# Cross attention in a fused block: which iteration does which job, when small loads are issued, and how the queries reach SBUF

### What is the reference?

```python
q = _split_heads(Q @ WQ_w.T + WQ_b)          # Q: (8, 64, 512), normalised x
k = _split_heads(K @ WK_w.T + WK_b)          # K = V = context: (8, 1601, 512)
v = _split_heads(V @ WV_w.T + WV_b)
scores = jnp.einsum('bhqd,bhkd->bhqk', q, k) / jnp.sqrt(jnp.float32(D_K))
scores = jnp.where(mask == 0, jnp.float32(1e-09), scores)
attn = jax.nn.softmax(scores, axis=-1)
out = jnp.einsum('bhqk,bhkd->bhqd', attn, v)
```

### What does the change do?

The stores of `qT` leave the first stage. The first batch's queries are copied from `qT` to `q_raw` within SBUF; four stores to a scratch of another layout follow the mask's load, and the first key job that overwrites `qT` waits for them on ScalarE. A later batch's queries come by one load instead of four. Small loads are issued in iteration 5 instead of 3, the fourth context load in iteration 3 instead of 4. The context splits go to the ends of iterations 2 to 5, and jobs are dealt anew, their number unchanged.

```diff
@@ query_stage, sync engine
-                for c in range(NK):
-                    sp.wait_ge(q_ready, c + 1)
-                    sp.dma_start(io["qT"][:, c, :], qT[:, c, :]).then_inc(keep["q_out"], 16)
-
@@ iteration
-def iteration(p, jobs, early=(), middle=(), start=False):
+def iteration(p, jobs, early=(), middle=(), late=(), start=False):
...
-            + list(middle) + list(jobs[2:3]) + [("H", p)] + list(jobs[3:]) + product)
+            + list(middle) + list(jobs[2:3]) + [("H", p)] + list(jobs[3:]) + list(late) + product)
@@ batch_steps
-               + iteration(0, keys_of(0, 0, 1) + keys_of(1, 2) + values_of(0) + keys_of(1, 3) + values_of(1, 2, 3, 4), start=True)
-               + iteration(1, values_of(5, 6, 7, 8, 9, 10, 11, 12), start=True))
+               + iteration(0, keys_of(0, 0, 1) + keys_of(1, 2) + values_of(0) + keys_of(1, 3) + values_of(1, 2, 3, 4, 5), start=True)
+               + iteration(1, values_of(6, 7, 8, 9, 10, 11, 12) + keys_of(1, 0), start=True))
     else:
-        out = (iteration(0, keys_of(1, 2) + values_of(8) + keys_of(1, 3) + values_of(9))
-               + iteration(1, values_of(10, 11, 12)))
+        out = (iteration(0, keys_of(1, 2) + values_of(9) + keys_of(1, 3) + values_of(10))
+               + iteration(1, values_of(11, 12) + keys_of(1, 0)))
     if not more:
-        for p, (c, j) in enumerate(((1, 0), (2, 2), (2, 0), (3, 2)), 2):
-            out += iteration(p, keys_of(c, j, j + 1))
+        out += iteration(2, keys_of(1, 1) + keys_of(2, 2)) + iteration(3, keys_of(2, 3, 0)) + iteration(4, keys_of(2, 1) + keys_of(3, 2))
+        out += iteration(5, keys_of(3, 3))
...
-    out += iteration(2, keys_of(1, 0, 1) + keys_of(2, 0, 1))
-    out += iteration(3, keys_of(2, 2, 3) + keys_of(3, 2, 3), middle=[("C", 0)])
-    out += iteration(4, values_of(0, 1, 2, mark="'"), middle=[("C", 1)])
-    out += iteration(5, values_of(3, 4, 5, mark="'"), middle=[("C", 2)])
-    out += iteration(6, keys_of(0, 0, 1, 2, mark="'") + values_of(6, mark="'"), early=[("C", 3)])
-    out += iteration(7, keys_of(3, 0, mark="'") + keys_of(0, 3, mark="'") + keys_of(3, 1, mark="'") + values_of(7, mark="'"),
+    out += iteration(2, keys_of(1, 1) + keys_of(2, 0, 1, 2), late=[("C", 0)])
+    out += iteration(3, keys_of(2, 3) + keys_of(3, 2, 3) + values_of(0, mark="'"), late=[("C", 1)])
+    out += iteration(4, values_of(1, 2, 3, mark="'"), late=[("C", 2)])
+    out += iteration(5, values_of(4, 5, 6, mark="'"), late=[("C", 3)])
+    out += iteration(6, keys_of(0, 0, 1, 2, mark="'") + values_of(7, mark="'"))
+    out += iteration(7, keys_of(3, 0, mark="'") + keys_of(0, 3, mark="'") + keys_of(3, 1, mark="'") + values_of(8, mark="'"),
                      early=[("Q",)], middle=[("A",)])
@@ cross_attention, sync engine
                 def small(b):
-                    for odd in range(2):
-                        for rows in range(2):
-                            sp.dma_start(q_raw[rows * S:(rows + 1) * S, odd], io["qT"][odd * S:(odd + 1) * S, :, bass.ds(b * S, S)]).then_inc(q_in, 16)
+                    sp.dma_start(q_raw[:], io["qT"][:, :, :, b * S:(b + 1) * S]).then_inc(q_in, 16)
...
-                        sp.wait_ge(keep["q_out"], 16 * NK)
-                        small(0)
+                        for odd in range(2):
+                            for rows in range(2):
+                                sp.dma_start(q_raw[rows * S:(rows + 1) * S, odd], keep["qT"][odd * S:(odd + 1) * S, :, 0:S]).then_inc(q_in, 16)
                         mask(0)
+                        for odd in range(2):
+                            for rows in range(2):
+                                sp.dma_start(io["qT"][rows * S:(rows + 1) * S, odd, :, :],
+                                             keep["qT"][odd * S:(odd + 1) * S, :, :]).then_inc(keep["q_out"], 16)
...
                         if p == SLOTS and a.more:
+                            sp.wait_ge(ctx_ready[0], b + 2)
+                            load_context(sp, io, keep, b + 1, NC - 1, 0)
+                        if p == 4 and not a.first:
+                            sp.wait_ge(out_stored, 16 * b)
+                            sp.sem_inc(out_free, 1)
+                        if p == 5 and a.more:
+                            if a.first:
+                                sp.wait_ge(keep["q_out"], 64)
                             sp.wait_ge(q_ready, b + 1)
                             small(b + 1)
                             sp.wait_ge(mask_ready, b + 1)
                             mask(b + 1)
-                        if p == 4:
-                            if not a.first:
-                                sp.wait_ge(out_stored, 16 * b)
-                                sp.sem_inc(out_free, 1)
-                            if a.more:
-                                sp.wait_ge(ctx_ready[0], b + 2)
-                                load_context(sp, io, keep, b + 1, NC - 1, 0)
@@ cross_attention, scalar engine
-                    act.wait_ge(q_in, 64 * b + 64)
+                    act.wait_ge(q_in, 16 * b + 64)
...
+                        if a.first and s == ("K", 0, 0):
+                            act.wait_ge(keep["q_out"], 64)
@@ kernel
-    io["qT"] = nc.dram_tensor("scratch_qT", (P, NK, T), F32, kind="Internal").ap()
+    io["qT"] = nc.dram_tensor("scratch_qT", (P, 2, NK, T), F32, kind="Internal").ap()
```

### What does the profiler show before the change?

The page is one execution under the profiler, slowest core; times in us unless marked ns, Lnnn a source line. Parts: engine busy times, 40 slices in busy tenths (PEclk is TensorE's granted clock), DMA queues, the critical chain, the costliest instruction groups (busy, mean ns, idle before and its releaser), DMA issues. The chain is left out here.

```text
span 1368.4 us, 25060 instructions
## 1 busy us (share of the span) xinstructions
PE 1180.1 (86%) x10506; PEld 743.0 (54%) x10506; DVE 927.8 (68%) x1475; ACT 847.7 (62%) x999; POOL 73.5 (5%) x41
## 2 busy tenths in 40 slices
PE   5899998998999989989899738887466799999995
PEld 2445554554555545545555424564244778888883
DVE  5346766766667667666666615666576989999982
ACT  3436767767667667766776721913144678888872
POOL 0000000000000000000000000012011011111110
PEclk9999999999999999999999958998787899999998
DMA  6326566576575664665754562080124599999982
GB/s 230 101 62 144 88 142 123 98 140 127 101 161 98 130 141 87 149 127 97 160 99 80 109 190 92 22 195 1 39 93 170 204 352 361 369 359 366 366 289 46
DMA packets 305840, 215.76 MB, mean 158 GB/s; under 512 B 238000, under 2 KB 264240, under 8 KB 305584
## 3 DMA queue, kind: packets, MB, share of 16 engines
q1 hardware_dynamic: 303424, 208.92, 57.5%
q0 software_dynamic: 2304, 5.24, 2.0%
HBM read 148.08 MB, written 12.58 MB: 117 GB/s over the span
## 5 line engine op out<-in xcount | busy, mean ns | idle before, releaser
L690 PE MATMUL x_ring<-wv_s,ctx_s 128*128 128x512 f16 (+1 forms) x1248 | 280.6, 382 | 1.8 <-DVE qT L583 1.8
L690 PE MATMUL x_ring<-ctx_s,wk_s 128*128 128x402 f16 x1536 | 270.9, 335 | 4.3 <-DVE ctx_s L124 2.8
L1654 DVE SCALAR_TENSOR_TENSOR e_w<-e_raw,e_w 128x2048 f16<-128x2048 f32 x90 | 204.2, 2287 | 27.4 <-ACT e_w L1650 27.4
L690 PEld LDWEIGHTS x_ring<-ctx_s,wk_s 128*128 128x128 f16 x1536 | 147.0, 98 | 125.7 <-issue 17.2
L690 PEld LDWEIGHTS x_ring<-wv_s,ctx_s 128*128 128x128 f16 (+1 forms) x1248 | 121.7, 99 | 153.0 <-issue 10.6
L1650 ACT ACTIVATE e_w<-e_raw 128x2048 f16<-128x2048 f32 x90 | 169.4, 1902 | 0.0
L1862 PE MATMUL e_ps<-e_outT,e_w 128*128 128x128 f16 x2880 | 163.6, 220 | 2.6 <-DVE e_w L1654 1.4
L1862 PEld LDWEIGHTS e_ps<-e_outT,e_w 128*128 128x128 f16 x2880 | 161.5, 98 | 3.2 <-DVE e_w L1654 1.6
L507 ACT ACTIVATE x_v<-x_ring 128x512 f16<-128x512 f32 (+1 forms) x104 | 61.8, 595 | 111.4 <-PE x_ring L690 111.4
L583 DVE SCALAR_TENSOR_TENSOR x_prob_s<-x_prob,x_prob_s 128x1601 f16<-128x1601 f32 x64 | 116.7, 1823 | 16.2 <-ACT x_prob_s L533 16.1
L583 DVE SCALAR_TENSOR_TENSOR x_v<-x_ring,x_v 128x512 f16<-128x512 f32 (+1 forms) x104 | 71.8, 690 | 81.4 <-ACT x_v L507 80.7
(11 more groups left out here) (256 smaller groups left out, 1395.6 us busy)
## 6 DMA issues: line engine op xcount, KB each, us to landing
e_raw<-in_w SPq DMA_DIRECT2D x90, 1024.0 KB, 7.9
ctx_raw<-in_ctxT SPq DMA_DIRECT2D x32, 804.0 KB, 6.0
x_mask_raw<-in_mask SPq DMA_DIRECT2D x16, 400.2 KB, 5.4
x_q_raw<-scratch_qT SPq DMA_DIRECT2D x32, 64.0 KB, 2.6
x_probT<-x_prob_s SPq DMA_TRANSPOSE x128, 4.0
scratch_q_rel<-p_x SPq DMA_DIRECT2D x8, 256.0 KB, 3.7
scratch_q_rel<-p_attnT SPq DMA_DIRECT2D x8, 256.0 KB, 4.6
q_rel<-scratch_q_rel SPq DMA_DIRECT2D x4, 512.0 KB, 7.2
```

What stands on the lines that cost most here:

```text
L690: last = nc.tensor.matmul(out, a(i), b(j), start=(start and n == 0), stop=(stop and n == 2))
L1654: self.nc.vector.scalar_tensor_tensor(out=self.part(n, 1), in0=self.raw[:, n % RAW], scalar=W_SCALE, in1=self.part(n, 0), op0=ALU.mult, op ...
```

### How long did it take before?

| | |
|---|---|
| median of 3 runs | 1365.32 us (1363.68 to 1369.93) |
| profiled execution | 1370.17 us, span 1368.4 us |
| busy, share of span | PE 1180.1 us (86%), DVE 927.8 (68%), ACT 847.7 (62%) |
| 140 to 280 us (cross attention) | PE busy 133.26 of 140 us, DVE 97.71, ACT 101.40, granted clock 0.99 |
| 700 to 840 us (its last batch and after) | PE busy 100.48 of 140 us, granted clock 0.84 |
| starts of iterations 0 to 7 of one batch | 165.52, 177.12, 188.82, 199.32, 209.84, 223.87, 235.20, 246.69 us; the next batch at 257.75 |
| PE's longest wait before 140 us | 12.9 us, in the first stage, for the normalised rows |

### What did the forecast say?

TensorE was taken as the limit of cross attention. Terms of 24.8 + 5 + 11 = 41 us at most, with a sixth coming back as smaller waits, gave 35 us: 1331 us, range 1321 to 1349.

### What happened to the run time?

Change in run time: -1.3%.

| | before | after |
|---|---|---|
| median | 1367.3 us (1363.68 to 1369.93, 4 runs) | 1350.41 us (1347.44 to 1354.01, 4 runs) |
| span of the profiled execution | 1368.4 us | 1352.1 us |
| first scores (iteration 0 of the first batch) | 48.39 us | 47.70 us |
| iteration 0 of the last batch | 720.86 us | 703.68 us |

The ratio of the times is 0.9874, with a 95% interval of 0.9845 to 0.9902: the kernel is faster, clear of noise, but by less than 2%, and with 2% as the mark the time counts as the same, to which the prediction gave a chance of 0.05. The gain is 17 us, half of the 35 us forecast, and the time lies just outside the range. All of it is gained before the last batch; from there to the end both kernels take nearly the same (647.5 and 648.4 us of the spans).

What follows compares the result with a forecast made beforehand.

Steps and rivals of the forecast that it cites:

- the context splits at the ends of iterations: They delay VectorE's low half and maximum by under 2 us; little of it was expected to reach TensorE.
- the small loads in iteration 5: Moved there as three issues instead of six; some 3 us of issue delay becomes 2 and should fit.
- The wait of iteration 4: Cross attention, TensorE waiting for transposed low halves: 24.8 us to be gained, plus 5 us of lower clock after waits.
- The key job behind the last value tile: Covers TensorE's wait for that tile, 1.4 us in each of eight batches: 11 us to be gained.
- The first stage and the last batch: First stage's stores end no TensorE wait, 0 to 1 us; last batch's 12.9 us of output waits stay about unchanged.
- The way to a slower end: Late splits delay each low half; four iterations of each batch wait 2 us: +56 less 41, 1380 us, chance 0.03.

### Why was the prediction wrong, though its direction was right?

The forecast was 1331 us, within 1321 to 1349; 1350.4 us came out. The direction was right, the gain half of what was expected, and the step that failed can be named. Over the seven batches that prepare a next one, the trace has 28.0 us won in iteration 4, 7.0 in iteration 5 and 5.1 in iterations 1 to 3; 22.8 us were lost in iteration 6 and 1.0 in iteration 0. That leaves 16 of the 17 us measured.

**What failed: the context splits at the ends of iterations.** The prediction said that they delay VectorE by under 2 us and that little of it reaches TensorE. For three of the four that holds: with these three left late, and the fourth split and the small loads put back, the kernel took 1331.8 us. The fourth, moved from iteration 6 to the end of iteration 5, reaches it in full. The key and value jobs share three PSUM banks, so the fourth job of iteration 6 can't start before VectorE has read the first one's bank. Before, VectorE did that read 7.0 us into the iteration and split the context after it; with the split ahead it does it at 9.15 us, and TensorE, done with three jobs, waits 2.4 to 2.6 us in each of seven batches. This move alone, made in the kernel before, brought waits of 3.0 us and cost 25 us (1394.6 against 1369.2 us). The delay was sized as if only the low half and the maximum stood behind the split; the bank's read stands behind them too, and it had no slack: in the kernel before, TensorE already waited for it, some 0.25 us in each of seven batches. A read 2.2 us later made of that 2.4 us and more.

**What was hidden: the small loads in iteration 5.** The prediction said that their three issues, one for the queries and two for the mask, would fit ahead of iteration 6. They don't. With the fourth split put back alone, the bank's wait went, and TensorE waited 1.4 to 3.3 us in the same iteration for the transpose that is issued 2.1 to 2.7 us late behind those loads; the kernel took 1346.8 us. The issue delay was forecast well, at 2 us. What the forecast left out is the landing: behind those loads the transpose took 6.6 to 8.4 us from issue to landing, and 4.0 to 4.7 with the loads and the split put back. With the small loads put back alone the kernel took 1347.3 us and the bank's wait stayed, 1.6 to 2.6 us. Only with both back did iteration 6 fall from 14.7 to 11.1 us on average, and the kernel to 1331.8 us. **So the main cause of the measured outcome: the waits of iteration 4 were indeed removed (35 us in iterations 4 and 5 over seven batches), and iteration 6 gave 22.8 us of it back, to one context split put ahead of the read of a bank; and the new place of the small loads stood behind that as a second cause.** By itself this second one leaves iteration 6 at 92.8 us over seven batches, against 77.4 with both undone. That the kernel with both put back takes 1331.8 us, next to the forecast 1331, doesn't make the steps right: it is another kernel than the one forecast.

**The wait of iteration 4** was put at 24.8 us, with 5 us for the lower clock behind it: 30 us. 35 us came (28.0 and 7.0). But the reason given, that the small loads move away, is not needed for most of it. With the small loads left in iteration 3 and the rest of the change made, iterations 4 and 5 still won 31 us; whether their move alone, in the kernel before, would have cured the wait was not tried. The new query path, with one load in place of four, brought 13 us by itself (1353.4 against 1366.2 us): four issues took SyncE 2.96 us, one takes 1.05. The Trainium skill, DMA: Bandwidth & Descriptors, section Rules for kernel authors, advises one transfer over 128 partitions in place of two over halves, as these only serialize. The trace agrees with the advice, by SyncE's 1.05 us for the same 256 KB; whether the halves serialize no run here shows. The other part came with splits and jobs dealt anew: the high half is begun 1.8 to 1.9 us earlier against iteration 4 and the low half is ready 1.3 us later, so the high half's transpose and the loads behind it are issued before the low half comes. Which of the two, splits or jobs, does that was not tried apart; the split that stood before this high half takes 1.53 us, the value job put into iteration 3 lengthens it by about 0.6.

**The key job behind the last value tile** was to bring 11 us. The wait of 1.4 us did go everywhere, but iteration 2 got waits for the transpose in its place, 0.5 to 0.8 us in six of seven batches. The job's move alone, made in the kernel before, brought nothing: 1365.3 us, ratio 0.999 (0.9966 to 1.0015). In the whole change iterations 1 to 3 together are 5.1 us shorter, half of what was expected.

**The first stage and the last batch** were put at 0 to 1 us and no change: first scores came 0.7 us earlier, which is within the scatter (single executions with the old first stage reached them at 46.5 to 48.5 us, with the new one at 45.2 to 47.7), and seven iterations of the last batch took 61.8 against 62.7 us.

**The way to a slower end** that was named, late splits delaying the low halves in four iterations, was near in kind: a late split did cost, but in one iteration, through a bank and not through a low half.

### What carries over to other kernels?

Before work is moved on an engine that has idle time, list everything that stands behind it in program order up to the next read that frees a buffer for the bounding engine, and take its slack from the small waits that the profile already shows: a wait of 0.3 us there means no slack, and 2 us of delay came out as 2 to 3 us in each round. An iteration can hold two waits that end nearly together, of which the profile shows only the later; undoing one of two causes then brings little (3.6 us or 3.1 us by the medians, within the scatter of the runs), undoing both brings 18.6. A load issued ahead of a transpose is to be priced by its issue time and by the transpose's later landing: here 2 to 4 us of the one and some 3 us of the other in each round. And when a sum of moves comes out at half its size, a table of iteration lengths, before and after, finds the loss in one look.

### What did the runs show of the hardware?

The same wait costs differently from batch to batch. In iteration 6 of the changed kernel TensorE waits 2.4 to 2.6 us in each of seven batches, but three of these iterations take 13.65 to 13.95 us and four 15.2 to 15.53. In the third batch (granted clock in the third column from the end, in shares of 2.4 GHz):

```profile
318.00:328.00 10.00, 7.39 (x49) 3.90 (x46) 7.64 (x13) 7.12 (x9) 0.00 (x0) 1.00 0.78 159
328.00:335.00 7.00, 7.00 (x53) 3.78 (x54) 3.43 (x5) 3.95 (x8) 0.00 (x0) 0.76 0.61 112
```

```profile
327.92 4.02 PE L693 MATMUL x_ring<-wv_s,ctx_s 128*128 128x512 f16 x12 [2.61 <-DVE qT L586]
```

Up to the end of the wait the clock was full; in the 7 us behind it it was granted for 0.76, a mix of the levels 1.2 and 2.4 GHz, and the value job that took 2.76 us in the second batch took 4.02. So a wait of 2.6 us costs 2.6 us, or some 1.7 us more where the clock falls behind it. The Trainium skill, TensorE: Matmul & The Clock Gate, section What's actually happening, says that the clock follows the engine's recent activity and that the number of slow matmuls varies from run to run of one kernel; here it varies between like batches of one run. With the fourth split moved alone, too, iteration 6 grew by 23.5 us over seven batches, where waits of 3.0 us in place of 0.3 make 19. Part of the scatter between runs of one kernel (1340 to 1350 us with the fourth split back) may come of it; that was not looked into.

A load that lands sooner isn't always the better one: four loads of 64 KB each landed in 2.6 us at the median, one of 256 KB in 4.5 us. Yet the one is better, for what stands behind it in SyncE's program: in the second batch the transpose of iteration 4 was issued 3.3 us after its low half was ready before (216.48 against 213.19), and 1.1 us with the new query path alone (210.40 against 209.29).

A DMA transpose issued right behind loads lands late, too. In iteration 4 it took 6.4 to 7.0 us from issue to landing before, 6.8 to 8.2 us with the new query path alone, and 3.8 us in six of seven batches of the changed kernel, where the small loads are gone from there. So in that second batch the transpose, issued 2.2 us sooner against its low half, took 1.7 us more to land.
